# The second feed-forward stage's blocks in two lists, first and second choices, in a kernel of four layers

**Trace summary.** The page is one execution under the profiler, slowest core; times in us unless marked ns, Lnnn a source line. Parts: engine busy times, 40 slices in busy tenths (PEclk is TensorE's granted clock), DMA queues, the critical chain, the costliest instruction groups (busy, mean ns, idle before and its releaser), DMA issues. The chain is left out here.

```text
span 2002.4 us, 39913 instructions
## 1 busy us (share of the span) xinstructions
PE 1708.6 (85%) x14208; PEld 1262.5 (63%) x14208; DVE 1081.9 (54%) x3473; ACT 908.2 (45%) x1886; POOL 850.2 (42%) x1265
## 2 busy tenths in 40 slices
PE   7999999999969799999997019994678984897898
PEld 4777777777757577777776007883455652565676
DVE  5667676667637566666663102335684333245676
ACT  4667676667625344444442003333651333443343
POOL 2444444444416444444442673446565454023222
PEclk9999999999979899999997559996777995999899
DMA  8000000000030000000001121213301211000000
GB/s 294 1 1 2 1 1 2 1 1 1 1 133 0 1 2 2 2 2 2 2 2 2 44 68 50 59 42 100 117 2 24 75 53 42 0 1 1 6 17 22
DMA packets 56890, 59.22 MB, mean 30 GB/s; under 512 B 20801, under 2 KB 50786, under 8 KB 55666
## 3 DMA queue, kind: packets, MB, share of 16 engines
q1 hardware_dynamic: 49042, 40.45, 6.7%
q0 software_dynamic: 6656, 13.74, 2.1%
q10 hardware_dynamic: 1008, 2.56, 0.3%
HBM read 40.90 MB, written 23.28 MB: 32 GB/s over the span
## 5 line engine op out<-in xcount | busy, mean ns | idle before, releaser
L1754 DVE CUSTOM_DVE_ANT_0 att_E<-att_S,later_keys 128x128 f32<-128x128 f32 (+1 forms) x512 | 152.5, 355 | 150.2 <-PE att_S L1655 150.2
L1826 ACT ACTIVATE att_E<-att_E,att_mx 128x128 f32<-128x128 f32 (+1 forms) x512 | 190.9, 443 | 54.1 <-DVE att_mx L1754 54.1
L1867 POOL TENSOR_TENSOR att_E<-att_E,att_rec 128x256 f32<-128x256 f32 x128 | 78.4, 612 | 314.3 <-DVE att_rec L1782 314.3
L1434 DVE TENSOR_TENSOR ffn_H<-ffn_up_ps,ffn_G 128x704 f32<-128x704 f32 (+1 forms) x72 | 56.9, 792 | 248.1 <-ACT ffn_G L1323 240.4
L1501 POOL DMA_INDIRECT back<-ffn_YS,ffn_XG x112 | 107.2, 957 | 144.6 <-DVE ffn_YS L1449 127.0
L1819 ACT ACTIVATE att_PT<-att_T 128x768 f32<-128x768 f32 x128 | 103.8, 811 | 69.4 <-PE att_T L1641 67.5
L1254 PE MATMUL ffn_up_ps<-w_f_up,ffn_XGT 128*128 x368 | 131.9, 498 | 3.9 <-DVE ffn_H L1434 2.7
L1868 POOL TENSOR_TENSOR att_E<-att_E,att_rec 128x512 f32<-128x512 f32 x128 | 133.0, 1039 | 0.0
L1323 ACT ACTIVATE ffn_G<-ffn_up_ps 128x704 f32<-128x704 f32 (+1 forms) x72 | 48.8, 677 | 176.7 <-PE ffn_up_ps L1254 176.7
L2087 DVE TENSOR_TENSOR att_QK<-att_pj,w_a_qk_bias 128x512 f32<-128x512 f32 x128 | 88.6, 692 | 73.1 <-PE att_pj L2030 69.1
L2163 POOL TENSOR_TENSOR att_E<-att_E,att_mx 128x512 f32<-128x512 f32 x64 | 66.8, 1043 | 136.7 <-DVE att_mx L2072 136.7
(11 more groups left out here) (347 smaller groups left out, 4223.8 us busy)
## 6 DMA issues: line engine op xcount, KB each, us to landing
ffn_XG<-rows SPq DMA_DIRECT2D x112, 65.0 KB, 1.9
ffn_XS<-back SPq DMA_DIRECT2D x24, 256.0 KB, 5.0
rows<-in_f_pad SPq DMA_DIRECT2D x1, 4680.0 KB, 27.9
w_f_up<-in_f_up SPq DMA_DIRECT2D x1, 2816.0 KB, 12.0
rows<-in_f_pad SPq DMA_DIRECT2D x1, 2600.0 KB, 35.1
w_f_up<-in_f_up SPq DMA_DIRECT2D x1, 2304.0 KB, 8.2
x_tok<-in_x_tok SPq DMA_DIRECT2D x1, 2048.0 KB, 14.4
out_x<-ffn_XN SPq DMA_DIRECT2D x8, 256.0 KB, 2.1
```

The source lines that it names most:

```text
L1754: nc.vector.tensor_tensor_reduce(E[:, g % NE, h, cols], S[:, h, cols], hidden, 1.0, 3e38, ALU.add, ALU.min, mx[:, g % 2, h, q:q + 1]).then ...
L1826: ex = nc.scalar.activation(e, e, ACT.Exp, bias=mx[:, g % 2, h, q:q + 1], scale=-1.0)
```

**Starting point.**

| what | measured |
|---|---|
| time, median of 3 runs | 2005.28 us |
| profiled execution: its time / its span | 2004.2 us / 2002.4 us |
| busy in the span: TensorE, weight loads, VectorE, ScalarE, GpSimd | 85%, 63%, 54%, 45%, 42% |
| row sends (L1491), both sparse stages | 96, 962 ns each |
| result sends (L1501), both sparse stages | 112, 957 ns each |
| state space: gate products (L2512, two passes each), one pass | 32, 593 ns each, 1689.7 to 1707 us |
| state space: gate activation (L2584) | 16, 597 ns each, 1691.8 to 1707.7 us |
| state space: ScalarE's table loads at L2609 and L2619 | one at each per step, 1283 ns |
| first feed-forward stage: maxima and their indices (L156, L159) | 587.9 to 594.7 us |

**Computes.**

```python
x = _layernorm(x + _L0_ffn_ref(x, ...))    # 8 experts, 2 chosen: dense here
x = _layernorm(x + _L1_attn_ref(x, ...))
x = _layernorm(x + _L1_ffn_ref(x, ...))    # 8 experts, 2 chosen
x = _layernorm(x + _L2_attn_ref(x))
x = _layernorm(x + _L2_ffn_ref(x, ...))    # 8 experts, 1 chosen, and a shared one
x = _layernorm(x + _L3_attn_ref(x, ...))   # state space

def _L1_ffn_ref(x, router_w, w1, v1, w2, bias):
    scores = softmax(xt @ router_w)
    expert_weights, expert_idx = top_k(scores, 2)
    h = gelu(einsum('td,edf->tef', xt, w1)) * einsum('td,edf->tef', xt, v1)   # d 128, f 352
    y = einsum('tef,efd->ted', h, w2)
    return sum over the 2 chosen of expert_weights * y[chosen] + bias

def _L3_attn_ref(x, ...):
    x_in, z = split(x @ in_proj_w.T)        # 256 + 256
    xc = conv1d(x_in) + conv_b
    delta, B from xc; h = scan(A_bar, B_bar)
    return ((h @ C_proj_w.T + xc * D) * silu(z)) @ out_proj_w.T
```

**Change tried.** In the second feed-forward stage there are now two lists, one of the first choices and one of the second, each padded by itself: 2 x (32 + 8) = 80 blocks. The first blocks are loaded when the first 32 sends have landed; the second list is sent by GpSimd between the result sends, eight sends ahead of the first and then two per step. The results of the first list are fetched while the second list's blocks run, and VectorE adds them in the last eight steps; the bias, too, is added amid the blocks. At the end of both sparse stages the shift by epsilon, the negated mean and the normalization of one tile in four move from GpSimd to VectorE. In the first feed-forward stage the routing finds the two largest logits by reductions over all tokens at once, no longer tile by tile, and the first tile is copied before the routing. In the state-space stage the gate silu(z) is computed within the steps, in the two PSUM banks of the delta and B products. The diff, cut:

```diff
+        if top == "pair":
+            low, first = self.low, self.first
+            iota = k["iota"][:, 0:E].rearrange("p (t e) -> p t e", t=1).to_broadcast([P, NT, E])
+            for r, hot in enumerate((comb, eq)):
+                link(nc.vector.tensor_reduce(top8[:, :, r:r + 1], lg[:, :, :], AX.X, ALU.max))
+                if r == 1:
+                    nc.vector.tensor_tensor(rt[:, :, 0:1], top8[:, :, 1:2], top8[:, :, 0:1], ALU.subtract).then_inc(self.route, 1)
+                link(nc.vector.tensor_tensor(low[:, :, :], lg[:, :, :], top8[:, :, r:r + 1].to_broadcast([P, NT, E]), ALU.is_lt))
+                link(nc.vector.scalar_tensor_tensor(out=low[:, :, :], in0=low[:, :, :], scalar=float(E), in1=iota, op0=ALU.mult, op1=ALU.add))
+                link(nc.vector.tensor_reduce(first[:, :, :], low[:, :, :], AX.X, ALU.min))
+                link(nc.vector.tensor_tensor(hot[:, :, :], iota, first[:, :, :].to_broadcast([P, NT, E]), ALU.is_equal))
+                if r == 0:
+                    link(nc.vector.scalar_tensor_tensor(out=lg[:, :, :], in0=comb[:, :, :], scalar=-1e30, in1=lg[:, :, :], op0=ALU.mult,
+                                                        op1=ALU.add))
+            dve.wait_ge(self.exp_done, 1)
+
+            link(nc.vector.tensor_scalar(rt[:, :, 2:3], rt[:, :, 1:2], 1.0, None, ALU.add))
+            link(nc.vector.reciprocal(wgt[:, :, 0:1], rt[:, :, 2:3]))
+            link(nc.vector.tensor_tensor(wgt[:, :, 1:2], rt[:, :, 1:2], wgt[:, :, 0:1], ALU.mult))
+            link(nc.vector.tensor_tensor(comb[:, :, :], comb[:, :, :], wgt[:, :, 0:1].to_broadcast([P, NT, E]), ALU.mult))
+            link(nc.vector.tensor_tensor(eq[:, :, :], eq[:, :, :], wgt[:, :, 1:2].to_broadcast([P, NT, E]), ALU.mult))
+            nc.vector.tensor_tensor(comb[:, :, :], comb[:, :, :], eq[:, :, :], ALU.add).then_inc(self.comb_ready, 1)
+            return
...
+            load_x(0, 0)
+            routing.scalar(act_eng)
...
-    NBLK, FC = K * NT + E, (F + P - 1) // P
+    NBLK, FC = K * (NT + E), (F + P - 1) // P
+    NL, KE = NT + E, K * E
...
+        EARLY, AHEAD = NBLK - 2 * NG, 6
...
+        def back_rows(g, r):
+            return out_rows[0:KT * P, :].rearrange("(k t p) c -> p k t c", k=K, p=P)[:, r, T4 * g:T4 * g + T4, :]
...
-            link(nc.vector.tensor_tensor_scan(endb[:, :], ones[:, 0:E], need[:, :, :].rearrange(flat), 0.0, ALU.mult, ALU.add))
+            for r in range(K):
+                part = slice(r * E, (r + 1) * E)
+                sc = nc.vector.tensor_tensor_scan(endb[:, part], ones[:, 0:E], need[:, part, :].rearrange(flat), float(r * NL), ALU.mult, ALU.add)
+            link(sc)
...
-            if bias is not None:
-                dve.wait_ge(acc_done, 8)
-            for g in range(NG):
-                dve.wait_ge(back[g], 16 * K)
-                x4 = x_tok[:, T4 * g:T4 * g + T4, :]
-                for r in range(K):
-                    nc.vector.tensor_tensor(x4, x4, result_rows(g, r), ALU.add).then_inc(sum_done, 1)
-                    dve.wait_ge(sum_done, K * g + r + 1)
-                if due(count := g):
-                    dve.wait_ge(stats_ready, count)
-                for u in range(T4):
-                    bn = nc.vector.bn_stats(BS[:, u, :], x_tok[:, T4 * g + u, :])
-                bn.then_inc(bn_done, 1)
-                dve.wait_ge(bn_done, g + 1)
-                if due(count := g - 1):
-                    dve.wait_ge(scale_ready, count)
-                for u in range(T4):
-                    st = nc.vector.bn_aggr(MV[:, g % 2, u, :], BS[:, u, :])
-                st.then_inc(stats_ready, 1)
+                        g = (b0 - EARLY) // 2
+                        if K == 2 and 0 <= g < NG:
+                            dve.wait_ge(acc_done, g + 1)
+                            dve.wait_ge(early[g], 16)
+                            x4 = x_tok[:, T4 * g:T4 * g + T4, :]
+                            nc.vector.tensor_tensor(x4, x4, result_rows(g, 0), ALU.add).then_inc(early_done, 1)
+            if K == 2:
+                dve.wait_ge(early_done, NG)
+            for g in range(NG + 1):
+                if g < NG:
+                    q = g % 2
+                    dve.wait_ge(back[g], 16)
+                    x4 = x_tok[:, T4 * g:T4 * g + T4, :]
+                    nc.vector.tensor_tensor(x4, x4, result_rows(g, K - 1), ALU.add).then_inc(sum_done, 1)
+                    dve.wait_ge(sum_done, g + 1)
+                    for u in range(T4):
+                        bn = nc.vector.bn_stats(BS[:, u, :], x_tok[:, T4 * g + u, :])
+                    bn.then_inc(bn_done, 1)
+                    dve.wait_ge(bn_done, g + 1)
+                    if due(count := g - 1):
+                        dve.wait_ge(scale_ready, count)
+                        dve.wait_ge(xn_ready, count)
+                    for u in range(T4):
+                        st = nc.vector.bn_aggr(MV[:, q, u, :], BS[:, u, :])
+                    st.then_inc(stats_ready, 1)
+                    dve.wait_ge(stats_ready, g + 1)
+                    nc.vector.tensor_scalar(VE[:, q, :, :], MV[:, q, :, 1:2], EPS, None, ALU.add)
+                    nc.vector.tensor_scalar(NM[:, q, :, :], MV[:, q, :, 0:1], -1.0, None, ALU.mult).then_inc(ve_ready, 1)
+                if g == 0:
+                    continue
+                p = (g - 1) % 2
+                dve.wait_ge(ve_ready, g)
+                dve.wait_ge(scale_ready, g)
+                x1 = x_tok[:, T4 * (g - 1) + 3, :]
+                nc.vector.tensor_scalar(x1, x1, NM[:, p, 3, :], RS[:, p, 3, :], ALU.add, ALU.mult).then_inc(dve_xn, 1)
...
-                pool.wait_ge(xs_ready, 6)
+                pool.wait_ge(xs_ready, 4)
                 pool.wait_ge(id_in, 16)
             pool.wait_ge(slots_ready, 1)
             pool.wait_ge(filled, 16)
-            for t in range(KT):
+            def send_x(t):
                 nc.gpsimd.indirect_dma_start(rows_dram, bass.IndirectOffsetOnAxis(ap=slots[:, t:t + 1], axis=0), XS[:, t, :], None)\
-                  .then_inc(x_sent, 16)
-            if bias is not None:
-                for q in range(8):
-                    x4 = x_tok[:, 4 * q:4 * q + 4, :]
-                    nc.gpsimd.tensor_tensor(x4, x4, bias.rearrange("p (t c) -> p t c", t=1).to_broadcast([P, 4, C]), ALU.add)\
-                      .then_inc(acc_done, 1)
+                  .then_inc(x_sent[t // NT], 16)
+
+            for t in range(NT):
+                send_x(t)
+            if K == 2:
+                pool.wait_ge(xs1_ready, 2)
             for b in range(NBLK):
+                if K == 2 and b % 2 == 0:
+                    for t in range(NT + AHEAD * (b > 0) + b, min(KT, NT + AHEAD + b + 2)):
+                        send_x(t)
+                    q = (b - (NT - AHEAD)) // 2
+                    if 0 <= q < 8:
+                        x4 = x_tok[:, 4 * q:4 * q + 4, :]
+                        nc.gpsimd.tensor_tensor(x4, x4, bias.rearrange("p (t c) -> p t c", t=1).to_broadcast([P, 4, C]), ALU.add)\
+                          .then_inc(acc_done, 1)
                 pool.wait_ge(y_ready, NSH // 2 + b // 2 + 1)
                 idx = XG[:, b % SLOTS, C:C + 1].bitcast(U32)
                 nc.gpsimd.indirect_dma_start(out_rows, bass.IndirectOffsetOnAxis(ap=idx, axis=0), YS[:, b % SENT, :], None)\
                   .then_inc(sent[b % SENT], 16)
             for g in range(NG):
                 q = g % 2
-                pool.wait_ge(stats_ready, g + 1)
+                pool.wait_ge(ve_ready, g + 1)
                 if due(count := g - 1):
                     pool.wait_ge(act_xn, count)
-                nc.gpsimd.tensor_scalar(VE[:, :, :], MV[:, q, :, 1:2], EPS, 1.0, ALU.add, ALU.mult).then_inc(pool_ln, 1)
-                nc.gpsimd.tensor_scalar(NM[:, :, :], MV[:, q, :, 0:1], -1.0, 0.0, ALU.mult, ALU.add).then_inc(pool_ln, 1)
-                pool.wait_ge(pool_ln, g * 3 + 2)
-                nc.gpsimd.tensor_tensor(RS[:, q, :, :], VE[:, :, :], k["neg_half"].rearrange("p (t c) -> p t c", t=1)
+                    pool.wait_ge(dve_xn, count)
+                nc.gpsimd.tensor_tensor(RS[:, q, :, :], VE[:, q, :, :], k["neg_half"].rearrange("p (t c) -> p t c", t=1)
                                         .to_broadcast([P, T4, 1]), ALU.pow).then_inc(pool_ln, 1)
-                pool.wait_ge(pool_ln, g * 3 + 3)
-                nc.gpsimd.tensor_tensor(BI[:, q, :, :], RS[:, q, :, :], NM[:, :, :], ALU.mult).then_inc(scale_ready, 1)
-                for u in range(2, T4):
-                    x1 = x_tok[:, T4 * g + u, :]
-                    xn = nc.gpsimd.tensor_scalar(x1, x1, NM[:, u, :], RS[:, q, u, :], ALU.add, ALU.mult)
-                xn.then_inc(xn_ready, 1)
+                pool.wait_ge(pool_ln, g + 1)
+                nc.gpsimd.tensor_tensor(BI[:, q, :, :], RS[:, q, :, :], NM[:, q, :, :], ALU.mult).then_inc(scale_ready, 1)
+                x1 = x_tok[:, T4 * g + 2, :]
```

(92 more changed lines are left out.)

22 lines of the change are left out of this document (13 added, 9 removed).

**Effect.** Change in run time: -2.8%.

The changed kernel took 1951.54 us, the median of 4 runs (1951.26 to 1952.7), beside 2006.36 us for the kernel before: ratio 0.9724, 95% interval 0.9705 to 0.9742, 54.8 us less. The profiled execution took 1951.35 us, its span is 1949.5 us, 52.9 us shorter than that of before (2002.4 us).

What follows compares the result with a forecast made beforehand. The second feed-forward stage's start was taken as bound by GpSimd's row sends, its blocks by TensorE, its end by GpSimd. Terms -40.5 + 18.4 - 7 - 3 - 12 - 3.5 + 0.5 = -47 us gave 1958 us, range 1947 to 1971.

Steps and rivals of the forecast that it cites:

- the start of the second feed-forward stage: Second feed-forward stage: first blocks need only 32 of GpSimd's 64 row sends, 40.65 us off the path (-40.5 in the sum).
- Eight blocks more: Second feed-forward stage: 80 blocks instead of 72, four more steps of 4.59 us, adding 18.4 us.
- the second list's sends would be hidden among the blocks: Second feed-forward stage: GpSimd's 5.05 us per 4.59 us step, over some 13 steps, should be hidden by eight result buffers.
- The end of the second stage: Second feed-forward stage's end, paced by GpSimd: half the results already added, three operations per group to VectorE; 7 us less.
- The end of the third stage: Third feed-forward stage, which shares the second stage's end: 3 us less.
- The state-space term: State-space stage: 19 us gate prologue goes, its products partly fill TensorE's waits in the loop; 12 us saved of 18.
- The rival for the other side: State-space loop: ScalarE's switching on its chain, 45 us, plus 16 us of held-up results: about 2013 us; chance slower 0.02.
- The first feed-forward stage's routing: First feed-forward stage: 32 searches, 6.8 us, become eleven operations of about 0.42 us; some 3.5 us shorter.
- The longer routing of the second feed-forward stage: Second feed-forward stage: its longer routing adds about 0.5 us.

Runs made afterwards that it cites:

- the run with the gates in front again: The changed kernel with the state-space stage of before: gates of all tokens first, then the eight steps without them; 1967.26 us, ratio 0.9819 to the kernel before.

**Why the prediction was right, and where its terms were off.**

The prediction was 1958 us in a range of 1947 to 1971 us; the kernel took 1951.54 us (2006.36 us before). The direction and the main terms were right, three terms were sized too small, and the shifts of TensorE's clock in the state-space stage were in no term.

The main cause is the start of the second feed-forward stage: TensorE waits for 32 row sends instead of 64. From the first send to the first block it was 84.0 us and is 44.1 us. With all 64 sends ahead of the first result the kernel took 1958.41 us; with both lists awaited as well before the first block is loaded, and the 80 blocks kept, the 84.0 us are back and it takes 1993.76 us. The stage is then 12 us longer than before (317.2 us beside 305.0 us), where the changed kernel has it 28 us shorter (277.0 us): all of that stage's gain hangs on this one wait. The term was 40.5 us, it measured 39.9 us.

Eight blocks more were priced at four steps of 4.59 us, 18.4 us; the blocks took 18.2 us longer. They bring no more rows (64 sends of 128 in both kernels), only padding, and they are paid in full: TensorE was already busy in 96% of the blocks' stretch. With one list of 72 blocks in the otherwise changed kernel it took 1978.47 us: the two lists bring 25 to 27 us net, by spans and by medians.

That the second list's sends would be hidden among the blocks was right, though GpSimd needs 5.05 us in a step of 4.59 us for 12 steps. But sending them there is not what gains: with all 64 sends put ahead of the first result and the first block still loaded after 32 (1958.41 us), the blocks take 1.5 us longer and no more (TensorE loses 1.27 us in one step). The eight result buffers cover the 18 us by which the first result leaves later. What else that run is longer by lies outside the blocks, 3.8 us of it in the last feed-forward stage, which was not edited.

The end of the second stage was to gain 7 us and gained 6.3 us, by two effects that do not simply add. From the last result send to the last copy of the turned tokens it went from 38.9 to 29.6 us. With the work divided as before, GpSimd adding epsilon, negating the means and normalizing two tiles in four, it is 5.6 us longer up to that copy (6.0 us up to the next stage); with one list, all results fetched and added at the end, it is 6.3 us longer. Each of the two alone leaves the other engine as the limit: GpSimd with 3.24 us a group, or VectorE with 3.17 us; together they bring it to 2.50 us. Against this stands a pause before the next stage, 4.8 us before and 7.8 us after.

The end of the third stage was mis-sized: 3 us forecast, 6.2 us measured. GpSimd went from 3.24 to 2.49 us per group, which over the seven intervals between eight groups makes 5.2 us of it, and with the work divided as before that end takes 6.1 us longer. The gain stopped there because VectorE, which took the three operations over, now works without a pause as well: its group takes 2.50 us.

The state-space term was mis-sized: 12 us forecast, 13.5 us measured, 13.4 us in the run with the gates in front again (1967.26 us). Of the prologue's 18 us the forecast charged 6 us to the loop, and that was nearly so. The gate products of the first step take 1.7 us of the stretch up to the first scan, and five of the next seven steps are longer by 0.4 to 0.8 us each, 3.3 us in all: in the full steps TensorE waited 0.63 us for the scan before and now waits for nothing, busy for 16.05 of 16.05 us. That makes 5.0 us.

What no term had is the clock. In the kernel before, TensorE waits 2.94 us for the scan at each of the first two steps, the convolution's 16 products after it take 4.76 and 4.90 us where they take 3.60 us in the later steps, and the granted clock of these two steps is 0.90. In the changed kernel gate products run in that time, the wait is 1.23 us, the clock stays at 1.00, and the two steps are 3.4 us shorter. Against this the stage's first products now run where TensorE has just been idle: the first 32 of the convolution take 9.76 us, which is 2.7 us more than at the later rate, at a granted clock of 0.89 instead of 1.00 in that stretch. That seven steps take 107.1 us with and without the gates is a coincidence: 3.3 us of gate work against 3.4 us of clock. The run with the gates in front again has the same 16.9 us in its first two steps and 15.2 us in the next four.

The rival for the other side, that ScalarE's switching between functions (two more table loads and two gate activations, 3.8 us a step) lay on the steps' chain, did not come about. Part of the timeline of ScalarE in one step of the changed kernel:

```profile
1703.62 0.82 ACT L2649 ACTIVATE ssm_XC<-ssm_xc_ps,w_s_conv_b 128x256 f32<-128x256 f32 x2
1704.46 1.28 ACT L2683 ACT_TABLE_LOAD   x1
1705.76 0.60 ACT L2683 ACTIVATE ssm_SZ<-ssm_dl 128x512 f32<-128x512 f32 x1
1706.49 0.60 ACT L2683 ACTIVATE ssm_SZ<-ssm_bm 128x512 f32<-128x512 f32 x1
1711.64 0.84 ACT L2649 ACTIVATE ssm_XC<-ssm_xc_ps,w_s_conv_b 128x256 f32<-128x256 f32 x2 [4.55 <-PE ssm_xc_ps L2574]
1712.50 1.28 ACT L2661 ACT_TABLE_LOAD   x1
1714.14 0.63 ACT L2661 ACTIVATE ssm_ex<-ssm_pre 128x512 f32<-128x512 f32 x1 [0.36 <-DVE ssm_pre L2742]
```

The load for the gate (1704.46) and the load back (1712.50) both lie where ScalarE would have waited: 4.55 us for the convolution remain, and after the second load it still waits 0.36 us for VectorE. The Trainium skill, in "ScalarE: Activation LUTs", section "What ACT_TABLE_LOAD costs", gives 1283 ns for a load and a drain of 1380 ns beside it for each switch; the trace agrees with the load (1.28 us) and shows no drain: the load starts 0.02 us after the end of the activation ahead of it (1703.62 + 0.82, 1704.46), and the next activation 0.02 us after the load's end (1704.46 + 1.28, 1705.76).

The first feed-forward stage's routing was to gain 3.5 us, and that stage with the attention behind it got 4.6 us shorter. The working given for the term, 6.8 us of searches for eleven operations of 0.42 us, makes only 2.2 us; from the first maximum to the finished weights VectorE's chain went from 10.7 to 7.4 us, as two comparisons and a conversion of before went as well. Besides, the first tile's up products now run ahead of the routing (586.7 us) where they came after it (595.7 us). No run isolates the two. The longer routing of the second feed-forward stage was to cost 0.5 us and cost 0.1 us.

The terms summed to -47 us; the traces show -52.9 us, of which the third stage's end accounts for 3.2 us, the state-space stage for 1.5 us and the first routing for 1.1 us.

**What to carry to other kernels.**

Where a stage can't start before a whole list is sent, cut the list so that the first part alone lets it start, and price the cut: here 40 us of waiting against 18 us for padding each part by itself. Find out which half of such a change gains, the earlier start or the interleaving: here a single wait did, and the buffers would have covered the rest. When work moves into a loop, compare the loop step by step and not by its sum: here the sum stayed at 107.1 us, while the full steps got 0.8 us longer and the first two 1.7 us shorter by the clock. And when work moves from the engine that paces a stage to another, look which engine has no pause afterwards: here both, so the next operation taken off GpSimd alone would bring little (not shown by a run).

**What the runs showed of the hardware.**

The same last feed-forward stage took 149.6 us in the changed kernel and 153.4 us in the kernel with all sends first, where nothing of it was edited. Its first 30 us in the two:

```profile
1799.90:1830.00 30.10, 24.54 (x120) 18.09 (x121) 21.06 (x68) 11.47 (x16) 8.42 (x7) 0.84 0.01 1
```

```profile
1804.20:1834.30 30.10, 24.54 (x102) 17.64 (x103) 19.02 (x65) 10.38 (x15) 8.41 (x7) 0.70 0.00 1
```

The granted clock was 0.84 in one and 0.70 in the other, and TensorE got through 120 and 102 products in the same time. The stretch follows a pause between stages. Over all seven kernels traced here, the stage took 149.6 to 149.8 us in four, with 0.83 or 0.84 in that stretch, 153.3 and 153.4 us in two, with 0.70, and 151.3 us in one, with 0.78; what decides between them is open. The Trainium skill, in "TensorE: Matmul & The Clock Gate", section "Part 1: The HAM clock gate (the "warmup" mystery)", says that the clock has two levels, 1.2 and 2.4 GHz; the traces agree, with 0.50, the lower level, while TensorE waits for the sends, and 0.98 in the blocks, nearly all at the upper. For experiments it means that some 4 us of a kernel's time can hang on how a later stage happens to start, so a difference of that size is read from the edited stage.

At the end of the second stage GpSimd's power operation on 128 x 4 elements took 1.42 to 1.53 us in seven of eight groups and 1.01 us in the last (1368.55 us), where VectorE had nothing left to do beside it. In the same place of the kernel with the ends divided as before, other 128 x 4 operations took 0.58 us at one time and 0.20 us at another, but the power operation 1.01 us (1354.84 us) though VectorE was at work. The two engines may hinder each other in some operations; no run isolates it.

The pause between the second feed-forward stage and the next, in which no engine works, was 4.8 us before, 4.5 us with one list, and 7.8 to 8.2 us in all five kernels with two lists. Why is open; it takes 3 us off the gain.
